# Score matmuls of the first attention cut from 128 contracted partitions to 32

## The chip, the cores and the metric

The kernel runs on one NeuronCore of a Trainium2 chip. What is measured is the device time of one launch in microseconds. A comparison of two kernels is made between runs on the same chip.

## The reference, cut to what matters

The program is a small two-layer network on a batch of 2 sequences of 1024 tokens, 256 wide: a cross attention with 16 heads of 16 features, a mixture of 8 experts, a second cross attention with 16 heads of 64, and a second mixture of 16 experts. The context has 154 rows per sequence. Only the first attention is touched:

```python
q = (Q @ Wq + bq).reshape(B, Sq, 16, 16).transpose(0, 2, 1, 3)
k = (K @ Wk + bk).reshape(B, Sk, 16, 16).transpose(0, 2, 1, 3)
scores = jnp.einsum('bhqd,bhkd->bhqk', q, k) / jnp.sqrt(jnp.float32(16))
attn = jax.nn.softmax(scores, axis=-1)
out = jnp.einsum('bhqk,bhkd->bhqd', attn, v)
```

Each score is a sum over 16 features of one head.

## The kernel before, in words

The program runs in stages, each with its own instruction streams for the engines: context (keys and values of the first attention), first attention (`attention0_stage`), routing, first experts, second attention, routing, second experts, combination. The stages follow each other; the change lies in the first attention alone.

There the 2048 tokens are cut into 16 tiles of 128. The transposed queries `qT` have the features of 8 heads on the 128 partitions (16 each) and two halves `h` side by side. They are kept as two parts, high and low, and so are the keys. A product of two such numbers is made as three: high by high, high by low, low by high, all added in the same PSUM bank (the helper `product`, whose matmul is line 152).

The keys were spread beforehand by `spread_keys`: `keys0[part]` holds, for batch, half and head, a 128 x 154 block that is zero but for that head's own 16 partitions. So a matmul of all 128 partitions of `qT` (the stationary operand, 128 queries) against the blocks of two heads (308 moving columns) gives the scores of two heads: the zeros keep the other heads out. Heads a and a+1 of such a pair lie on 32 partitions next to each other, starting at partition 0, 32, 64 or 96.

`score(t, h, b)` makes the scores of one half of the heads: two groups `g`, each with two pairs `q`, each with three products, so 12 matmuls. The two pairs of a group go to two neighbouring banks (`group_bank(g) + q`), and a group may start once the group two before it has been taken out of the banks (`shifted`). VectorE's `shift` takes the row maximum of a group (line 607) and subtracts it (line 611), ScalarE raises it (line 565), TensorE turns it (`turn`, line 473), ScalarE copies it out (line 571), TensorE weighs the values with it (`weigh`, line 484), VectorE divides (lines 639 and 641). `turn_x` (line 444) and `project_q` (line 451) prepare the queries of the next tile, `turn_o` (line 495) and `project_o` (line 501) finish the tile before, and VectorE adds the result to X (line 647).

The order on TensorE is written out by hand, in `tile`: score 0, turn_x of the next tile, turn and weigh of the last tile's half 1, score 1, project_q of the next tile, turn of half 0, turn_o of the last tile, weigh of half 0, project_o of the last tile. These streams are loops over the tiles.

A second place in the program matters for the reading: `pair_product` in the routing stage (line 1125), which multiplies once over 128 and then over 26 context rows, and the matmul behind it (line 1136).

Of the kernel before, what the change touches and what calls it, by code (L numbers as in the profile page):

```python
# [28 lines left out]
BATCH, SEQ, CTX = 2, 1024, 154  # L29
# [7 lines left out]
H0, HD0 = 16, 16  # L37
HALF_HEADS = P // HD0
HALVES = H0 // HALF_HEADS
GROUP = 4  # L40
# [97 lines left out]
def at_least(eng, sem, value):  # L138

    if not isinstance(value, int) or value > 0:  # L140
        eng.wait_ge(sem, value)
# [7 lines left out]
def product(nc, out, left, right, first, last):  # L149

    for n, (a, b) in enumerate(((0, 0), (0, 1), (1, 0))):
        ins = nc.tensor.matmul(out, left(a), right(b), start=first and n == 0, stop=last and n == 2)  # L152
    return ins
# [244 lines left out]
def attention0_stage(k):  # L398
    nc = k.nc
    k.stage_begins()  # L400
    with ExitStack() as own_memory:
        def sb(name, shape, dt=F32):
            return own_memory.enter_context(nc.sbuf_tensor(name, shape, dt))
# [5 lines left out]
        qT = [sb(f"qT_{part}", [P, HALVES, P], F32R) for part in PARTS]  # L409
# [25 lines left out]
        def group_bank(g):  # L435
            return 2 * (g % 2)

        with nc.Block() as block:
            @block.tensor
            def _(pe):  # L440
# [14 lines left out]
                def score(t, h, b):  # L455
                    if h == 0:
                        pe.wait_ge(qT_ready, t + 1)
                    for g in (2 * h, 2 * h + 1):
                        at_least(pe, shifted, 4 * t + g - 1)
                        for q in range(2):  # L460
                            a = (g % 2) * GROUP + q * 2
                            last = product(nc, k.PS[:, group_bank(g) + q, 0:2 * CTX],
                                           lambda m: qT[m][:, h, :],
                                           lambda n: k.keys0[n][:, b, h, a:a + 2, :], True, True)
                        last.then_inc(scored, 1)

                def turn(t, h):
# [37 lines left out]
                def tile(t, b, before, after):  # L505
                    score(t, 0, b)
                    if after:
                        pe.wait_ge(x_in_ready, t + 2)
                        turn_x(t + 1)
                    if before:  # L510
                        turn(t - 1, 1)
                        weigh(t - 1, 1, b_before(t, b))
                    score(t, 1, b)
                    if after:
                        project_q(t + 1)
                    turn(t, 0)
                    if before:
                        turn_o(t - 1, t + 2 if after else TILES)
                    weigh(t, 0, b)
                    if before:  # L520
                        project_o(t - 1)
# [1659 lines left out]
```

## Time and profile before

| | |
|---|---|
| median of 3 runs | 1133.43 us (1117.74, 1133.43, 1134.06) |
| the profiled execution | 1117.74 us, of which the span of the trace is 1115.9 us |
| TensorE busy in the span | 870.3 us |
| VectorE, ScalarE, GpSimd busy | 730.1, 501.9, 321.9 us |
| granted TensorE clock, mean | 0.886 of full speed |
| first attention, from its first score matmul to the next stage's first matmul | 52.90 to 274.78 us |

Busy times overlap between engines and don't add up to the span. The profiled execution is the fastest of the three; the other two are 1.4% above it. TensorE's granted clock has two levels, 1.0 (2.4 GHz) and 0.5 (1.2 GHz); a figure in between is a mean over a stretch. A matmul's duration in the trace is longer than the distance between two starts, since matmuls are pipelined: rates are read from starts.

### The profile page before, as it was taken

What the parts mean: (1) busy time and instruction counts of PE and PEld (TensorE: products, weight loads), DVE (VectorE), ACT (ScalarE), POOL (GpSimd) and SP (SyncE); (2) the same over time, 40 slices, a digit from 0 to 9 for tenths busy, and PEclk for the clock granted to TensorE, in tenths of its full rate; (3) what the DMA queues carried; (4) which work ended last, traced back from release to release, by engine and by line L of the source; (5) the groups of instructions that cost most, each with busy time, mean ns of one, the idle gap of its engine ahead of it and who ended that gap; (6) DMA issues with size and microseconds to landing.
All of it is one profiled execution on the core that took longest, in us unless ns stands there. A gap on an engine that the chain in (4) does not pass through costs nothing. (4 is left out here: it accounts for less than half of the span.)

```text
span 1115.9 us, 18760 instructions
## 1 busy us (share of the span) xinstructions
PE 870.3 (78%) x6366; PEld 806.0 (72%) x6366; DVE 730.1 (65%) x1514; ACT 501.9 (45%) x902; POOL 321.9 (29%) x276
## 2 busy tenths in 40 slices
PE   3299999998995999999236699999995003999980
PEld 2299999987555999999225688988985003999980
DVE  6776767775644577676356777777774854576645
ACT  0044444443326787787112344444442005787840
POOL 2600000000270133333135433444431470143330
PEclk8599999999997999999657899999998556999995
DMA  6910000000043667763440000000000213676626
GB/s 190 332 60 0 0 1 1 0 0 1 1 152 105 231 205 228 235 208 135 169 169 1 1 1 1 1 1 0 0 1 1 108 58 114 224 234 233 211 76 233
DMA packets 56759, 109.37 MB, mean 98 GB/s; under 512 B 18870, under 2 KB 43741, under 8 KB 49034
## 3 DMA queue, kind: packets, MB, share of 16 engines
q1 hardware_dynamic: 47306, 93.79, 25.4%
q0 software_dynamic: 4896, 9.49, 2.3%
q10 hardware_dynamic: 4512, 5.51, 1.4%
q8 instruction: 26, 0.43, 0.2%
q14 instruction: 19, 0.16, 0.0%
HBM read 85.58 MB, written 27.11 MB: 101 GB/s over the span
## 5 line engine op out<-in xcount | busy, mean ns | idle before, releaser
L924 DVE TENSOR_TENSOR e_w_low<-w_sb,e_w_high 128x2048 fp32r<-128x2048 f32 x54 | 123.6, 2288 | 105.1 <-ACT e_w_high L863 72.4
L152 PE MATMUL PS<-e_rowsT_high,e_w_high 128*128 128x256 f32 x432 | 126.4, 293 | 15.5 <-DVE e_w_low L924 12.5
L152 PE MATMUL PS<-e_rowsT_low,e_w_high 128*128 128x256 f32 x432 | 125.7, 291 | 0.0
L152 PE MATMUL PS<-e_rowsT_high,e_w_low 128*128 128x256 f32 x432 | 125.7, 291 | 0.0
L152 PE MATMUL PS<-e_w_high,e_hT_high 128*128 128x256 f32 x432 | 124.0, 287 | 0.0
L152 PE MATMUL PS<-e_w_high,e_hT_low 128*128 128x256 f32 x432 | 122.3, 283 | 0.0
L152 PE MATMUL PS<-e_w_low,e_hT_high 128*128 128x256 f32 x432 | 122.2, 283 | 0.0
L909 POOL TENSOR_TENSOR e_seen<-half_neg 128x1 f32 (+1 forms) x27 | 45.6, 1690 | 255.2 <-DVE e_y L958 255.2
L571 ACT ACTIVATE pT<-PS 128x512 f32<-128x512 f32 (+1 forms) x96 | 47.0, 524 | 115.7 <-PE PS L473 114.4
L152 PEld LDWEIGHTS PS<-e_rowsT_high,e_w_high 128*128 128x128 f32 x432 | 86.8, 201 | 16.7 <-DVE e_w_low L924 13.0
L882 ACT ACTIVATE e_h<-PS,e_b_sb 128x256 f32<-128x256 f32 x216 | 88.6, 461 | 0.1
L924 DVE TENSOR_TENSOR e_hT_low<-e_h,e_hT_high 128x512 fp32r<-128x512 f32 x108 | 70.8, 688 | 24.5 <-ACT e_hT_high L888 24.5
L152 PEld LDWEIGHTS PS<-e_rowsT_low,e_w_high 128*128 128x128 f32 x432 | 86.7, 201 | 0.0
L152 PEld LDWEIGHTS PS<-e_rowsT_high,e_w_low 128*128 128x128 f32 x432 | 86.5, 200 | 0.0
L857 ACT ACTIVATE e_w_high<-w_sb 128x2048 fp32r<-128x2048 f32 x27 | 51.5, 1909 | 73.4 <-PEq L1878 61.0
L152 PEld LDWEIGHTS PS<-e_w_high,e_hT_high 128*128 128x128 f32 x432 | 82.8, 192 | 0.0
L152 PEld LDWEIGHTS PS<-e_w_low,e_hT_high 128*128 128x128 f32 x432 | 82.8, 192 | 0.0
L152 PEld LDWEIGHTS PS<-e_w_high,e_hT_low 128*128 128x128 f32 x432 | 82.7, 192 | 0.0
L484 PE MATMUL PS<-values,pT 128*128 128x34 f32 x640 | 74.6, 274 | 0.0
L484 PEld LDWEIGHTS PS<-values,pT 128*128 128x128 f32 x640 | 73.9, 192 | 0.1
L863 ACT ACTIVATE e_w_high<-w_sb 128x2048 fp32r<-128x2048 f32 x27 | 51.6, 1910 | 46.6 <-PE PS L152 46.6
L888 ACT ACTIVATE e_hT_high<-e_h 128x512 fp32r<-128x512 f32 x108 | 68.3, 633 | 3.4
(276 smaller groups left out, 2323.1 us busy)
## 6 DMA issues: line engine op xcount, KB each, us to landing
w_sb<-in_e0w SPq DMA_DIRECT2D x30, 1024.0 KB, 6.4
w_sb<-in_e1w SPq DMA_DIRECT2D x24, 1024.0 KB, 5.7
e_rows<-slots SPq DMA_DIRECT2D x27, 257.0 KB, 6.3
slots<-zeros SPq DMA_DIRECT2D x13, 514.0 KB, 17.2
made<-zeros SPq DMA_DIRECT2D x8, 512.0 KB, 8.8
Y<-made ACTq DMA_DIRECT2D x8, 512.0 KB, 6.4
X<-in_x SPq DMA_DIRECT2D x4, 512.0 KB, 9.1
rows_out<-made SPq DMA_DIRECT2D x4, 512.0 KB, 7.9
```

The source lines that it names most:

```text
L152: ins = nc.tensor.matmul(out, left(a), right(b), start=first and n == 0, stop=last and n == 2)
L484: last = nc.tensor.matmul(k.PS[:, BANK_V, a:a + 2 * VW], pT[:, h, c, :], k.values0[:, b, h, c, :, :], start=c == 0, stop=c == CHUNKS - 1, ...
L571: nc.scalar.activation(pT[:, h, c0:c0 + m, :], k.PS[:, BANK_T + (NF * h + f) % 2, 0:m * P].rearrange("p (c q) -> p c q", c=m), ACT.Copy).t ...
L857: nc.scalar.activation(w1_parts[0][:, r, :, :], w1_sb[:, :, :], ACT.Copy).then_inc(w1_high, 1)
L863: nc.scalar.activation(w2_parts[0][:, r, :, :], w2_sb[:, :, :], ACT.Copy).then_inc(w2_high, 1)
L882: last = nc.scalar.activation(h[:, f, :], k.PS[:, q, (f - q * CPB) * W:(f - q * CPB + 1) * W], ACT.Gelu, bias=b1_sb[:, r, f:f + 1])
L888: nc.scalar.activation(hT[0][:, r, part, :], h[:, part, :], ACT.Copy).then_inc(h_high, 1)
L909: nc.gpsimd.tensor_tensor(seen[:, bass.ds(2 * i[0] + i[1], 1)], k.half_neg[:, 0:1], k.half_neg[:, 0:1], ALU.add)
L924: return nc.vector.tensor_tensor(to, of, high.bitcast(F32), ALU.subtract)
```

## The change

In `score` the helper is replaced by the matmul itself. It contracts over `pair`, the 32 partitions of the two heads, and leaves the other 96 out, whose products were zeros. The loops are swapped: the three products are outside, the two pairs inside, so that two successive matmuls work on different sets of 32 partitions and write two different banks. Count, moving columns, banks and the results are as before.

```diff
@@ -457,11 +457,13 @@
                     for g in (2 * h, 2 * h + 1):
                         at_least(pe, shifted, 4 * t + g - 1)
-                        for q in range(2):
-                            a = (g % 2) * GROUP + q * 2
-                            last = product(nc, k.PS[:, group_bank(g) + q, 0:2 * CTX],
-                                           lambda m: qT[m][:, h, :],
-                                           lambda n: k.keys0[n][:, b, h, a:a + 2, :], True, True)
+                        for n, (m, w) in enumerate(((0, 0), (0, 1), (1, 0))):
+                            for q in range(2):
+                                a = (g % 2) * GROUP + q * 2
+                                pair = slice(a * HD0, (a + 2) * HD0)
+                                last = nc.tensor.matmul(k.PS[:, group_bank(g) + q, 0:2 * CTX],
+                                                        qT[m][pair, h, :], k.keys0[w][pair, b, h, a:a + 2, :],
+                                                        start=n == 0, stop=n == 2)
                         last.then_inc(scored, 1)
```

The built program gives these matmuls a tile of the array of 32 rows by 128 columns, at row 0, 32, 64 or 96; all other matmuls of the first attention keep 128 by 128. The second matmul of `pair_product`, with 26 rows, has a tile of 32 by 128 in both kernels.

On TensorE the first two groups (heads 0 to 3 and 4 to 7) of the first tile stand in this order before; a row is one matmul, and the names are the output, the moving operand and the stationary one:

```order
L152 MATMUL PS<-keys_high,qT_high 128x308
L152 MATMUL PS<-keys_low,qT_high 128x308
L152 MATMUL PS<-keys_high,qT_low 128x308
L152 MATMUL PS<-keys_high,qT_high 128x308
L152 MATMUL PS<-keys_low,qT_high 128x308
L152 MATMUL PS<-keys_high,qT_low 128x308
```

and this way after the change, where x2 stands for the two pairs (the two groups up to the turning of the next x):

```order
L464 MATMUL PS<-keys_high,qT_high 128x308 x2
L464 MATMUL PS<-keys_low,qT_high 128x308 x2
L464 MATMUL PS<-keys_high,qT_low 128x308 x2
L464 MATMUL PS<-keys_high,qT_high 128x308 x2
L464 MATMUL PS<-keys_low,qT_high 128x308 x2
L464 MATMUL PS<-keys_high,qT_low 128x308 x2
L444 MATMUL PS<-plain_pack,xin 128x128 x2
```

The first block shows one group of six matmuls, pair 0 and then pair 1; in the second each product is made for both pairs before the next product. Nothing else has moved, on this engine or on another.

## Rows read from the trace of the kernel before

**Rows 1.** The page: span, TensorE's busy time, granted clock in 40 slices

```profile
span 1115.9 us, 18760 instructions
PE 870.3 (78%) x6366; PEld 806.0 (72%) x6366; DVE 730.1 (65%) x1514; ACT 501.9 (45%) x902; POOL 321.9 (29%) x276
PEclk8599999999997999999657899999998556999995
```

**Rows 2.** Stretches: length, busy PE, PEld, DVE, ACT, POOL, granted clock, DMA share, GB/s

```profile
173.26:186.65 13.39, 12.89 (x102) 12.12 (x101) 9.83 (x23) 5.88 (x11) 0.40 (x1) 1.00 0.00 1
186.65:199.93 13.28, 12.78 (x102) 12.11 (x101) 9.82 (x23) 5.88 (x11) 0.40 (x1) 1.00 0.00 0
52.90:274.78 221.88, 211.33 (x1591) 199.22 (x1591) 155.69 (x364) 93.63 (x176) 10.03 (x17) 0.96 0.03 13
```

**Rows 3.** Timeline of TensorE over one tile: start, us, instruction, shape, count

```profile
173.26 0.49 PE L152 MATMUL PS<-keys_high,qT_high 128*128 128x308 f32 x1
173.59 0.30 PE L152 MATMUL PS<-keys_low,qT_high 128*128 128x308 f32 x1
...
175.16 0.38 PE L444 MATMUL PS<-plain_pack,xin 128*128 128x128 f32 x2
175.38 1.04 PE L473 MATMUL PS<-plain_pack,probs 128*128 128x128 f32 x8
176.94 2.32 PE L484 MATMUL PS<-values,pT 128*128 128x34 f32 x20
179.09 0.39 PE L152 MATMUL PS<-keys_high,qT_high 128*128 128x308 f32 x1
179.31 0.30 PE L152 MATMUL PS<-keys_low,qT_high 128*128 128x308 f32 x1
...
180.86 1.06 PE L451 MATMUL PS<-xT,wq 128*128 128x128 f32 x8
181.76 1.04 PE L473 MATMUL PS<-plain_pack,probs 128*128 128x128 f32 x8
...
186.65 0.49 PE L152 MATMUL PS<-keys_high,qT_high 128*128 128x308 f32 x1
```

**Rows 4.** Waits within that tile: who for whom, us, times, longest

```profile
DVE inv L639 <- PE PS L484: 2.0, 2, 1.3
DVE X L647 <- PE PS L501: 0.5, 1, 0.5
DVE peak L607 <- PE PS L152: 0.4, 1, 0.4
```

**Rows 5.** Timeline of VectorE and ScalarE in that tile

```profile
177.38 0.86 DVE L611 TENSOR_TENSOR probs<-PS,peak 128x308 f32<-128x308 f32 x2
178.27 0.72 ACT L565 ACTIVATE probs<-probs 128x616 f32<-128x616 f32 x1
```

**Rows 6.** Timeline of TensorE in the routing stage, around the 26-row matmuls

```profile
323.47 0.38 PE L1125 MATMUL PS<-kn,vn 128*128 128x128 f32 x2
323.79 0.37 PE L1125 MATMUL PS<-kn,vn 26*128 26x128 f32 x1
324.00 0.27 PE L1125 MATMUL PS<-kn,vn 26*128 26x128 f32 x1
324.20 0.48 PE L1136 MATMUL PS<-wo,kvT 128*128 128x256 f32 x1
...
325.78 0.38 PE L1136 MATMUL PS<-wo,kvT 128*128 128x256 f32 x1
...
329.79 0.80 PE L1125 MATMUL PS<-kn,vn 128*128 128x128 f32 x4
...
331.05 0.80 PE L1125 MATMUL PS<-kn,vn 128*128 128x128 f32 x4
```

**Rows 7.** Two falls of the clock, stretches as in Rows 2

```profile
157.40:160.80 3.40, 3.40 (x14) 3.03 (x14) 1.29 (x4) 0.08 (x1) 0.00 (x0) 0.55 0.00 0
219.04:222.60 3.56, 3.56 (x17) 3.56 (x17) 2.15 (x5) 0.00 (x0) 0.00 (x0) 0.52 0.00 0
```

**Rows 8.** Timeline of TensorE in the second of these falls

```profile
219.30 0.46 PE L152 MATMUL PS<-keys_low,qT_high 128*128 128x308 f32 x1
```

## The prediction

> **What bounds the kernel now.** I read the page first: TensorE is busy for 78% of the span, more than any other engine, but unevenly over the slices [rows 1]. So the price of a change in the first attention has to be read from that stage. The stretches show it: from 52.90 to 274.78 us TensorE is busy for 211.33 of 221.88 us, and a tile in steady state takes 13.39 or 13.28 us with TensorE busy for 12.89 or 12.78 and VectorE for 9.8 [rows 2]. The timeline shows TensorE going from one step of the tile to the next without a gap that matters [rows 3], and the waits of that tile say the same from the other side: VectorE waits for TensorE for 2.0 + 0.5 + 0.4 = 2.9 us [rows 4]. So TensorE bounds this stage, and each tenth of a microsecond taken off its tile comes off the time 16 times, until VectorE's 13.39 - 2.9 = 10.5 us bind.
>
> **The matmuls.** Their number stays: 24 per tile, 384 in all. Over full 128 rows one starts every (175.16 - 173.59) / 11 = 0.143 us, or (180.86 - 179.31) / 11 = 0.141 [rows 3]. The two blocks of a tile take 1.90 and 1.77 us, together 3.67. Of this 24 x 0.142 = 3.41 is the steady rate; 0.26 is paid at the two entries, where the first matmul follows one of another kind.
>
> No row shows two matmuls on different rows of the array, so I bound the price of a round (one product, both pairs). Not below 0.142 us: each still streams 308 columns, and the fastest case is that both do it together. Not above 0.284, one after the other as now: this excludes no gain and no loss yet, since the loss comes from the switches below. Between them lies 0.215, twice the smallest distance that this stage shows between two matmuls with their weight loads: (179.09 - 176.94) / 20 = 0.108 us for matmuls of 34 columns [rows 3]. I take 0.142. The nearest row for sharing the array is none; what decides is that the two matmuls of a round have their own rows, own weights and own banks, and that weight loads are already hidden behind a running matmul: 0.142 is little more than what the 308 columns need by themselves at 2.4 GHz (0.128). Then 12 rounds take 12 x 0.142 = 1.70, and the gain is 1.71 us per tile.
>
> **The switches.** The matmuls around the blocks stay at 128 rows, so TensorE changes its tile of the array twice per block, 4 times per tile. The trace has such changes: the 26-row matmuls of the routing stage, which have a tile of 32 rows. The two 128-row matmuls start 0.38 - 0.27 = 0.11 us apart; the next matmul, of 26 rows, starts 323.79 - 323.58 = 0.21 later and lasts 0.10 longer than the one behind it (0.37 against 0.27), so 0.31 instead of 0.11: 0.20 for the way in. On the way out 324.20 - 324.00 = 0.20, and the matmul lasts 0.48 instead of 0.38: 0.30 instead of 0.11, so 0.19 [rows 6]. The loop of that stage confirms the sum: one turn takes 331.05 - 329.79 = 1.26 us, where four matmuls of 0.11 and two twice as wide (0.22) would need 0.88, so 0.38 for both ways [rows 6]. This speaks against the change: 4 x 0.2 = 0.8 us per tile. Its bounds: 0.8 if it comes on top of the entries' 0.26, and 0.8 - 0.26 = 0.54 if it takes their place. I take the middle, 0.67, since nothing says which.
>
> The Trainium skill's page TensorEngine Tiling (Array Packing), Key Properties, says that a change of the tiling mode drains TensorE, while a change of the tile alone doesn't. By that rule the trace agrees for the first half (0.19 and 0.20 us); the second half no row here shows. Without the drain the sum would be that of the rival "free switches" below.
>
> **The sum.** Per tile 1.71 - 0.67 = 1.04 us, over 16 tiles 16.6, with bounds 1.71 - 0.8 = 0.91 (14.6) and 1.71 - 0.54 = 1.17 (18.7). Against the profiled execution, 1117.74 us (1.8 more than its span), this gives 1101; against the median of the runs shown, 1133.43, it gives 1117. The profiled execution is the lowest of three and the other two lie 16 us above, a spread that the profile of one doesn't explain; I forecast by the median.
>
> **What could be late next.** Everything else in the stage keeps its price, and I charge nothing for the following waits. The third group of scores waits until VectorE has emptied the second (line 611): this ends 4.98 us into the tile (177.38 + 0.86 - 173.26), and TensorE now comes there half a block after 179.09, at 6.7 us [rows 3, 5]. With the whole gain of the first block and half of the second (1.3 us) it comes at 5.4: 0.4 us of cover left. The turn of half 0 needs ScalarE's second raise, over at 178.27 + 0.72 - 173.26 = 5.73, and TensorE gets there at 8.50, later at 6.8 [rows 3, 5]. If these covers were gone, the tile would stop shrinking, at a gain of about 1.7 us. VectorE's floor of 10.5 us is below the new 12.3. Stages after the first attention start earlier by the same amount and wait for nothing that began before.
>
> **Rivals.**
>
> *One weight load after another.* If 0.108 us is a floor for each matmul with its weights, whatever rows it uses, a round costs 0.215 and the 24 matmuls 24 x 0.108 = 2.59. Gain 3.41 - 2.59 = 0.82, less 0.67: 0.15 per tile, 2.4 us in all, so 1131. For it speaks that matmuls of 34 columns can't go faster than 0.108 [rows 3]; against it, only that these all load the same rows of the array. By the Trainium skill's page TensorE: Matmul & The Clock Gate, LDWEIGHTS (loading the stationary operand), a load takes its columns divided by 1.2 GHz, whatever the contraction; for 128 columns that is an estimate of 107 ns, which the trace's 0.108 agrees with. Whether loads for different rows overlap no run here shows.
>
> *No overlap at all.* The change then does not do what its order suggests: 0.284 per round, the switches on top. 0.67 x 16 = 10.7 us slower (8.6 to 12.8), 1144. For it speaks that no row shows sharing; against it nothing but the separate rows and banks.
>
> *Free switches.* The change of tile costs only what the entries cost today. Gain 1.71 x 16 = 27.4, 1106, which is 2.4%. Against it stand rows 6.
>
> *The clock falls more often, the end on the slower side.* In this stage the granted clock fell to its half for a stretch around 104, 158.4 and 220 us (two of the three stand in [rows 7]), each time behind a weigh block, where TensorE streams only 34 columns per 0.108 us. One fall costs 3.56 x (1 - 0.52) = 1.7 us [rows 7]. The score blocks, TensorE's densest work (a matmul of 308 columns lasts 0.30 us, 0.46 at half clock [rows 3, 8]), become shorter, so the thin part of a tile gets a larger share. There are 32 weigh blocks; ten more falls (17 us) eat up the gain, and from (22.7 + 16.6) / 1.7 = 23 more the kernel is over 2% slower; at a fall behind all of the other 29 it would be 29 x 1.7 - 16.6 = 33 us slower, 1166. Against it: the routing stage from 317 to 334 us, with narrow matmuls, two switches per 1.26 us and its own 26-row tiles, lies in a slice at nine tenths or more [rows 1], so such work does not by itself lose the clock. I expect one or two more falls and leave them in the range.
>
> **Chances and range.** Full overlap with paid switches 0.42; serial weight loads 0.24; free switches 0.15; no overlap 0.12; the clock 0.07. About 2%, some 22.7 us, is what a measurement of this kernel tells from no change. Faster by more than that needs free switches, or a full overlap whose switches cost under 0.3 us per tile: 0.15 + 0.04 = 0.19. Slower by more than that needs the clock, or no overlap with dearer switches: 0.07 + 0.02 = 0.09. Within: 0.72. The likeliest case gives 1117. The range goes down to 1098, near which full overlap lies if the runs repeat the profiled execution's level (1117.74 - 18.7 = 1099), and up to 1144, the middle of no overlap. Outside stay the clock, half of no overlap, and free switches at the lower level (1090): about 2 in 10.
>
> **What the changed profile would show.** Full overlap: two score matmuls start a few hundredths of a microsecond apart, the next two 0.14 later; a block takes about 0.85 + 0.4 us and a tile in steady state 12.3. Serial loads: starts 0.11 apart, a block near 1.7, a tile near 13.2. No overlap: starts 0.14 apart, a tile near 14.0. Switches: the first score matmul and the first one behind a block start or end about 0.2 us late; if they don't, the tile is at 11.6. VectorE's waits for TensorE shrink from 2.9 us to about 1.9, and none of TensorE's for line 611 or 565 appears. The clock: more than five falls in the stage. I would be wrong if the time of a round were set by something that neither the columns nor the weight loads show, such as the reading of two operand streams at once, or if other stages moved.

## The result, and the profile after

The changed kernel's median is 1129.92 us over 12 runs (1124.5 to 1132.87); the kernel before, timed beside it, has 1133.74 us over 12 runs (1114.23 to 1140.19). The reported ratio is 1.0121, 95% interval 1.0086 to 1.0157: 1.2% slower, less than the 2% that count as a difference here. The medians say 0.3% faster. The two figures differ because the runs of the kernel before lie in two groups, and the ratio is formed from the runs near the fastest of each kernel: the lower group before, and all runs after. Over all sessions of this study the kernel before ran 57 times: 17 runs between 1112.6 and 1119.8 us (median 1114.7), 40 between 1129.7 and 1141.7 (median 1134.4). The changed kernel ran 16 times, always between 1124.5 and 1133.2 (median 1129.2). So it is about 5 us faster than the upper group and 14.5 us slower than the lower.

The page of the changed kernel, against [rows 1]:

```profile
span 1126.9 us, 18760 instructions
PE 872.7 (77%) x6366; PEld 785.6 (70%) x6366; DVE 729.1 (65%) x1514; ACT 502.7 (45%) x902; POOL 322.1 (29%) x276
PEclk8588889888685899999857899999998556999995
```

TensorE's busy time is not smaller than before, though the score matmuls overlap. What has changed is the row of the clock: eights in the slices of the first attention (the third to the tenth, but for one nine), where [rows 1] had nines alone, and then 6, 8 and 5, where 9, 9 and 7 stood.

**One tile.** The timeline of TensorE over one tile at full clock (start, us, instruction, shape, count), against [rows 3]. The trace writes the score matmuls as 32x308; the listing of the order above has 128x308 for them.

```profile
171.04 0.20 PEld L464 LDWEIGHTS PS<-keys_high,qT_high 32*128 32x128 f32 x4 [0.33 <-issue]
171.04 0.43 PE L464 MATMUL PS<-keys_high,qT_high 32*128 32x308 f32 x4
171.29 0.32 PE L464 MATMUL PS<-keys_low,qT_high 32*128 32x308 f32 x4
171.43 0.32 PE L464 MATMUL PS<-keys_high,qT_low 32*128 32x308 f32 x4
171.74 0.44 PE L444 MATMUL PS<-plain_pack,xin 128*128 128x128 f32 x2
172.02 1.04 PE L475 MATMUL PS<-plain_pack,probs 128*128 128x128 f32 x8
...
173.58 2.32 PE L486 MATMUL PS<-values,pT 128*128 128x34 f32 x20
175.83 0.43 PE L464 MATMUL PS<-keys_high,qT_high 32*128 32x308 f32 x4
...
176.46 1.16 PE L451 MATMUL PS<-xT,wq 128*128 128x128 f32 x8
177.46 1.04 PE L475 MATMUL PS<-plain_pack,probs 128*128 128x128 f32 x8
178.74 0.44 PE L475 MATMUL PS<-plain_pack,probs 128*128 128x128 f32 x2 [0.25 <-ACT pT L573]
179.63 0.43 PE L497 MATMUL PS<-plain_pack,O 128*128 128x128 f32 x2 [0.45 <-DVE qT_low L632]
...
183.12 0.43 PE L464 MATMUL PS<-keys_high,qT_high 32*128 32x308 f32 x4
```

The count is the point. Not two but four matmuls run together (x4, 0.43 us from the first start to the last end): the two pairs of group 0 and the two of group 1, one on each quarter of the rows. The next four follow 0.25 and 0.14 us later. The program order has six matmuls of group 0 first, so those of group 1 overtake some of them. A block of 12 takes 0.70 and 0.63 us instead of 1.90 and 1.77, and the tile 183.12 - 171.04 = 12.08 instead of 13.39.

This tile is the exception, though. Stretches from one `turn_x` to the next, for this tile and the two behind it (length, busy time of each engine, granted clock, DMA):

```profile
171.74:183.83 12.09, 11.14 (x103) 9.58 (x101) 9.68 (x23) 6.08 (x11) 0.40 (x1) 1.00 0.00 1
183.83:196.99 13.16, 12.20 (x103) 10.19 (x101) 10.00 (x24) 6.08 (x11) 0.40 (x1) 0.90 0.00 0
196.99:210.48 13.49, 12.54 (x105) 10.54 (x101) 9.78 (x24) 5.96 (x11) 0.40 (x1) 0.88 0.00 0
```

Of the 13 tiles between 65 and 238 us it is the only one without time at half clock. The others take 12.7 to 13.7 us, most of them 13.5, no less than the 13.28 of a tile before. One fall of the clock costs a tile 13.5 - 12.1 = 1.4 us, about as much as the change saves in it.

**The stage.** Stretches from 64 us to the end of the attention loop, of the kernel before and of the changed one (length, busy time of each engine, granted clock, DMA):

```profile
64.00:270.00 206.00, 198.12 (x1517) 187.33 (x1516) 146.31 (x342) 89.11 (x169) 5.21 (x13) 0.98 0.00 0
```

```profile
64.00:266.00 202.00, 188.68 (x1528) 161.58 (x1526) 146.02 (x344) 90.88 (x170) 5.21 (x13) 0.89 0.00 0
```

The clock's mean falls from 0.98 to 0.89. In these stretches it is at half 3 times before and 13 times after, for 3.4 us each: 10 us at half clock against 44. The profiles of the experiments below agree. With scores over 128 rows this stage has, from 64 us on, 4 falls in the kernel before again, 4 with the order alone changed and 5 with the routing loop mended; with scores over 32 rows in both blocks of a tile it has 11 to 14 in all five. The next stage's first matmul comes at 269.4 instead of 274.8 us, 5.4 earlier.

**Behind the stage.** The routing stage loses more than that. It takes 84.3 us (269.4 to 353.7) instead of 64.5 (274.8 to 339.3). The loop of pair products, timeline of TensorE in the changed kernel:

```profile
325.64 0.70 PE L1138 MATMUL PS<-wo,kvT 128*128 128x256 f32 x2 [1.92 <-DVE kvT L1271]
326.18 0.80 PE L1127 MATMUL PS<-kn,vn 128*128 128x128 f32 x4
...
329.60 1.36 PE L1127 MATMUL PS<-kn,vn 128*128 128x128 f32 x4
...
331.90 1.36 PE L1127 MATMUL PS<-kn,vn 128*128 128x128 f32 x4
```

One turn takes 331.90 - 329.60 = 2.30 us, where [rows 6] had 1.26: the loop runs at half clock, from 327.6 us to its end. So does most of the router's loop ahead of it, from 283.2 to 300.3 us. Stretches of 283 to 300 us and of the pair loop, in the kernel before and in the changed one:

```profile
283.00:300.00 17.00, 16.10 (x114) 11.97 (x113) 7.57 (x25) 7.54 (x18) 3.00 (x1) 1.00 0.00 1
317.80:338.90 21.10, 20.28 (x97) 15.33 (x96) 7.58 (x23) 6.44 (x16) 11.89 (x11) 1.00 0.18 63
```

```profile
283.00:300.00 17.00, 17.00 (x68) 12.50 (x67) 3.19 (x15) 3.45 (x9) 0.00 (x0) 0.51 0.00 1
319.20:353.00 33.80, 31.68 (x96) 23.15 (x96) 7.53 (x23) 6.53 (x16) 13.22 (x11) 0.62 0.12 41
```

The same 96 or 97 matmuls take 33.8 us instead of 21.1. The 5.4 us won are gone at the pair loop's start (1.4 us later than before) and 14 us are lost at its end. The question for the experiments: did the change do this, or does the kernel before do it too, in the executions that the profile of before didn't show?

### The profile page after: what moved, and what is told of

It reads as the page before. It is cut to its first block and busy times, and to the rows that moved or that the text cites. A ratio compares the mean times of both kernels' runs of the same rounds, so it can differ in the third digit from the quotient of the medians.

```text
span 1126.9 us, 18760 instructions
## 1 busy us (share of the span) xinstructions
PE 872.7 (77%) x6366; PEld 785.6 (70%) x6366; DVE 729.1 (65%) x1514; ACT 502.7 (45%) x902; POOL 322.1 (29%) x276
## 6 DMA issues: line engine op xcount, KB each, us to landing
slots<-zeros SPq DMA_DIRECT2D x13, 514.0 KB, 16.6
```

## The experiments

**The kernel before, again.** No edit.

> The kernel before, unchanged. In the profile of the changed kernel the first attention ends 5.4 us earlier (next stage's first matmul at 269.4 instead of 274.8 us), but the loop of pair products in the routing stage runs at half clock (a turn 2.30 us instead of 1.27) and the first expert starts 14 us later. Theory 1 (two levels): the kernel before has the same slow loop in most of its executions. Then its runs fall in two groups, about 1115 and 1131 to 1140 us, and the mean granted clock is lower in the upper group (0.886 in the profile of the lower group, about 0.86 to 0.87 in the upper). Theory 2 (the change causes the slow loop): its clock is the same in both groups, near 0.886, and the spread has another source.

Measured: 11 runs, 4 between 1112.6 and 1119.4 us and 7 between 1129.7 and 1141.7; the mean clock is 0.884 to 0.890 in the lower group and 0.867 to 0.876 in the upper. The profiled execution, 1132.51 us, is of the upper group. Its pair loop, and the wait ahead of it:

```profile
322.20:356.80 34.60, 32.48 (x96) 23.69 (x96) 7.55 (x23) 6.55 (x16) 13.27 (x11) 0.61 0.11 40
```

```profile
328.67 0.70 PE L1136 MATMUL PS<-wo,kvT 128*128 128x256 f32 x2 [1.92 <-DVE kvT L1269]
```

Theory 1 holds. The kernel before has the same slow loop in its upper group; the profile of before, on which the prediction was built, is of the other kind. In each of the eight slow profiles without an edit to that stage a fall of the clock in the router's loop comes first; then the third turn of the pair loop waits 1.92 us instead of 0.55 for VectorE's kvT, which is behind GpSimd's roots; then the clock falls and stays down until the loop's end. The profiles without that first fall (before, and the 32 rows alone below) have neither the long wait nor the slow loop. That this chain is causal was not tested link by link.

The slow profile of before also gives the fairer comparison. Its next stage begins at 276.2 us, 6.9 later than in the changed kernel, but its time is only 3.8 us longer (1132.51 against 1128.67). Its routing stage takes 81.3 us (276.2 to 357.5) where the changed kernel's takes 84.3: the router's loop is at half clock for 6.8 us (295.6 to 302.4) in the one and for 17.1 in the other. So the changed kernel gives about 3 us back in the routing stage even against a slow execution of the kernel before. All 32-row profiles with a slow router's loop have it at half clock for 13.6 us or more; why, no run shows.

**The order alone.**

```diff
-                                pair = slice(a * HD0, (a + 2) * HD0)
+                                pair = slice(0, P)
```

> The three products outside, the two pairs inside, but contracted over all 128 partitions as before. Theory: the order alone does nothing: one matmul every 0.142 us, a block 1.90 and 1.77 us, a tile 13.3 us, first attention over at 275 us. Rival: alternating the banks itself costs or gains, then a block differs by more than 0.1 us.

Measured: 4 runs, 1136.09, 1136.05, 1136.61 and 1115.95 us: one in the lower group, three in the upper. Timeline of the second block of a tile:

```profile
179.37 0.53 PE L464 MATMUL PS<-keys_high,qT_high 128*128 128x308 f32 x2
179.74 0.45 PE L464 MATMUL PS<-keys_low,qT_high 128*128 128x308 f32 x2
...
181.16 1.05 PE L451 MATMUL PS<-xT,wq 128*128 128x128 f32 x8
```

The block takes 1.79 us, as before (1.77). The order alone does nothing at 128 rows: the profile has 4 falls in the stage, as the slow profile of before.

**The 32 rows alone.** The loops in the order of before, the contraction as in the change.

```diff
-                        for n, (m, w) in enumerate(((0, 0), (0, 1), (1, 0))):
-                            for q in range(2):
+                        for q in range(2):
+                            for n, (m, w) in enumerate(((0, 0), (0, 1), (1, 0))):
```

> 32 partitions per matmul, but the three products of a pair one after the other, so that neighbours share their rows of the array and only the change of the pair brings new rows. Theory (matmuls start in order, and one waits for its rows): a block of 12 needs 9 starts 0.142 us apart and 3 that are free, about 1.3 + 0.3 us instead of 0.70 with alternation and 1.90 before; a tile about 12.9 us instead of 12.1. Rival (queued matmuls of other rows overtake): a block is about 0.7 us as with alternation.

> 32 partitions, the three products of a pair one after the other, a second time, for the comparison with the changed kernel on the same chip. Same theories: both alike, or only this one with runs under 1115 us.

Measured: 10 runs in the first session, 1104.6 to 1132.8 us, four of them below 1116, ratio 0.9926 (0.9879 to 0.9973), of these four to the lower group of before; 4 runs in a second, 1126.2 to 1133.4. Timeline of a block at full clock:

```profile
177.58 0.44 PE L464 MATMUL PS<-keys_high,qT_high 32*128 32x308 f32 x4
177.82 0.33 PE L464 MATMUL PS<-keys_low,qT_high 32*128 32x308 f32 x4
177.96 0.33 PE L464 MATMUL PS<-keys_high,qT_low 32*128 32x308 f32 x4
178.22 1.16 PE L451 MATMUL PS<-xT,wq 128*128 128x128 f32 x8
```

The block takes 0.64 us: the same as with alternation. My theory that matmuls start in program order fell, the rival held: the second pair's first product runs beside the first pair's. So the swap of the loops is worth nothing in the block; all of the effect on it is that of the 32 rows. And where the pair loop stays at full clock (the profiled execution, 313.6 to 334.7 us), part of the gain of the first attention arrives at the end: 1115.18 us against the 1117.74 of the profile of before, with the next stage begun 4.2 us earlier. The four runs below 1116 us have a median of 1109.3, against 1114.7 of the lower group before, but two more, 1121.7 and 1125.5, lie between the groups of before, and with them the median is 1113.3; which runs had the fast loop is known for the profiled one alone.

**The changed kernel, again,** on the same chip as the second run above.

> The changed kernel again, beside the next one. In its 12 runs it never showed the lower group of times, while the kernel with the same 32-row matmuls in the other order (products inside, pairs outside) showed 1104 to 1115 us in 4 of 10 runs, and both overlap alike in the first attention. Theory (luck of the phase, which differs by chip and session): on one chip both kernels show the same groups, or none. Rival (the order of the matmuls sets it): this one stays at 1124 to 1133 us with a granted clock of 0.849 to 0.858, the other shows runs under 1115 again.

Measured: 1128.84, 1127.28, 1125.2 and 1133.24 us. In that session neither kernel had a run below 1124, and the kernel before had one in seven. The session in which the 32 rows alone had four runs below 1116 us was also the one in which the kernel before was most often in its lower group (9 of 20). That fits the theory of phase and chip; but 0 of 16 runs in the lower group, against 17 of 57 before, leaves open whether the changed kernel reaches it at all. In its profile here the pair loop again takes 33.8 us, and the first attention has 11 falls.

**The scores twice.** A loop `for again in range(2)` around the products of a group.

> Each group's scores are computed twice in succession (the second time overwrites the first with the same values), else as the change: 48 score matmuls per tile instead of 24, overlapping by rows. A block should take about 0.70 + 0.57 us, a tile 12.1 + 1.1 = 13.2 us as before the change. It asks what makes the clock fall in the first attention (about 14 falls after the change, 3 before). Theory A, TensorE's share of time in dense streaming counts, however many rows: falls go back to 3 to 7. Theory B, what counts is the work of the array (rows or columns in total), which overlapped 32-row matmuls don't raise as a full block does: 10 falls or more. The total is then 5 to 25 us above the change.

Measured: 1147.52 us (1145.7 to 1147.95), ratio 1.0301 (1.0278 to 1.0324) to the lower group of before. Its pair loop is slow, so the upper group, 1134.4, is the better measure: 1.2% above it. A tile at full clock takes 13.3 us (starts of `turn_x` at 179.41 and 192.69), as the kernel before. There are 7 falls and the mean clock of the stage is 0.93:

```profile
64.00:281.00 217.00, 208.21 (x1903) 183.84 (x1902) 147.63 (x347) 92.12 (x172) 5.21 (x13) 0.93 0.00 0
```

That lies between the change (0.89, 13 falls) and the kernel before (0.98, 3), at the edge of theory A; theory B's ten or more didn't come. Doubling the score matmuls takes away about half of the falls, but two overlapped rounds of 32 rows in the same tile time don't hold the clock as the 128-row matmuls do (30 us at half clock instead of 10). Neither theory alone says how many falls there are.

**The routing loop mended, in both kernels.** The unused rows of the second context part are set to zero once, and the pair product multiplies over all 128 partitions, so that TensorE doesn't change its tile of the array there ("mended" means this edit from here on; the waits for `padded` ahead of the copies are left out here):

```diff
+                nc.gpsimd.memset(kn[:, :, 1, :], 0.0).then_inc(padded, 1)
+                nc.gpsimd.memset(vn[:, :, 1, :], 0.0).then_inc(padded, 1)
...
-... vn[0:rows, b, j, i * P:(i + 1) * P], kn[0:rows, b, j, i * P:(i + 1) * P], ...
+... vn[:, b, j, i * P:(i + 1) * P], kn[:, b, j, i * P:(i + 1) * P], ...
```

> The kernel before with one edit in the routing stage: the context rows 26 to 127 of the second part are set to zero, so that each pair product multiplies over 128 partitions both times, and TensorE never changes its tile of the array there. Theory: a turn of the loop of pair products falls from 1.27 us by the two changes of tile, 0.38 us, to about 0.88, so 6 us less in executions where that loop runs at full clock. If the denser loop also keeps or regains the clock, the upper group of times (1131 to 1140 us) disappears or comes close to the lower; if the clock there is decided before the loop, by the 1.92 us wait ahead of it, both groups stay, some 20 us apart or less.

> The changed kernel with the same edit in the routing stage. Theory: what kept the change from paying was that loop: with it mended this kernel is faster than the mended kernel before by what the first attention gives, 4 to 6 us, and below both kernels, at about 1105 to 1120 us. Rival: the loop stays at half clock and the time is at most 6 to 9 us below the change's 1130.

Measured, on one chip, where the kernel before had 7 of 7 runs in its upper group (1129.7 to 1139.8): the mended kernel before 1116.42 us (1112.44 to 1116.99), ratio 0.9834 (0.9799 to 0.9869); the mended changed kernel 1111.08 us (1108.02 to 1115.41), ratio 0.9797 (0.9758 to 0.9836). The second is faster than both kernels of this case, as its theory said. The medians of the two mended kernels differ by 5.3 us, in the forecast 4 to 6; with four runs each, whose ranges overlap, that is not clear of the noise (the means differ by 4.2, with a 95% interval of about 5 either way). The theory that the mended kernel before would be 6 us below the lower group did not come true: it is at the level of that group (1114.7), though no run is in the upper one. Nor is the difference of 5.3 us simply what the first attention gives. Stretches of the profiles from 64 us to the end of the first attention, and of the routing stage, the mended kernel before first:

```profile
64.00:279.10 215.10, 204.77 (x1533) 192.75 (x1532) 147.49 (x347) 89.86 (x170) 5.21 (x13) 0.95 0.00 0
279.10:338.20 59.10, 56.18 (x262) 33.88 (x262) 35.54 (x98) 19.70 (x39) 34.04 (x23) 0.97 0.20 72
```

```profile
64.00:265.20 201.20, 188.38 (x1538) 163.28 (x1537) 146.61 (x347) 91.25 (x170) 5.21 (x13) 0.90 0.00 0
265.20:334.60 69.40, 65.39 (x262) 40.09 (x262) 35.50 (x98) 19.70 (x39) 35.09 (x23) 0.83 0.17 61
```

The first attention ends 13.9 us earlier, and the routing stage takes 10.3 us longer, since in the mended changed kernel the router's loop is again at half clock (281.5 to 295.2 us) and the pair loop behind it has a longer wait and a fall; in the mended kernel before neither loop falls. So only the second of these profiles shows what the mend does behind such a fall. Timeline of the mended changed kernel in the pair loop:

```profile
321.06 0.70 PE L1139 MATMUL PS<-wo,kvT 128*128 128x256 f32 x2 [2.49 <-DVE kvT L1278]
...
323.33 1.06 PE L1139 MATMUL PS<-wo,kvT 128*128 128x256 f32 x2
...
326.33 0.60 PE L1139 MATMUL PS<-wo,kvT 128*128 128x256 f32 x2
...
327.21 0.60 PE L1139 MATMUL PS<-wo,kvT 128*128 128x256 f32 x2
```

Here too the third turn waits (2.49 us) and the clock falls (a matmul pair lasts 1.06 instead of 0.60 us). But it comes back at about 326 us, 3.4 us after its fall, where in the unmended loop it stayed down for 26 us. The pair loop takes 20.0 us with this fall and 17.1 without (the mended kernel before), where the unmended one takes 34.5 and 21.5. A turn takes 327.21 - 326.33 = 0.88 us, exactly the 0.88 that the rows of before gave without the two switches. The mend does more than take the switches away: the second product now works on 128 rows instead of 26. Which of the two brings the clock back no run separates.

**The work spread.** Single groups of scores between turn and weigh, in the kernel before and in the changed one. The new order on TensorE (VectorE takes group 3 before the new queries, ScalarE raises half 1 before it copies oT, and TensorE's weigh of half 0 now stands ahead of `turn_o`):

```diff
-                    score(t, 0, b)
+                    score(t, 0, b, (0,))
...
                         turn(t - 1, 1)
+                    score(t, 0, b, (1,))
...
-                    score(t, 1, b)
+                    score(t, 1, b, (0,))
+                    turn(t, 0)
+                    score(t, 1, b, (1,))
                     if after:
                         project_q(t + 1)
-                    turn(t, 0)
+                    weigh(t, 0, b)
```

> The kernel before with its score blocks cut into single groups and put between turn and weigh, so that TensorE's thin work (turn, weigh) never stands together for more than about 2.2 us, with VectorE's and ScalarE's order matched to it. Theory (a fall of the clock comes after a long thin stretch): no fall in the first attention instead of 3 or 4, and that stage 5 us shorter, if no new wait appears. Rival (what counts is the mean over a tile): as many falls as before.

> The same cut and order with the changed, 32-partition score matmuls. A tile has four blocks of 6 instead of two of 12: 2 overlap instead of 4, and there are 8 changes of tile instead of 4, so a tile at full clock takes about 12.1 + 1.0 us. Theory of the thin stretch: the 12 to 14 falls of the changed kernel in this stage drop below 5. Rival of the mean: they stay above 8, and the stage is about 15 us longer than the change's.

Measured: 1145.73 us (1143.4 to 1148.78), ratio 1.0101 (1.0064 to 1.0139), and 1258.81 us (1246.84 to 1262.03), ratio 1.1077 (1.1017 to 1.1137), both to runs of before in its upper group. The first has 2 falls, where the kernel before has 3 to 5, and a mean clock of 0.98 (so neither its theory of none nor its rival is borne out), and new waits: a tile takes about 14.0 us (`turn_x` at 180.38 and 194.44), among them 0.47 us for oT in each. The second is the surprise, and it is the rival of the mean, far stronger than I had put it:

```profile
64.00:393.00 329.00, 321.56 (x1548) 268.67 (x1548) 152.39 (x349) 92.82 (x169) 5.24 (x13) 0.55 0.00 0
```

Timeline of TensorE in the same kernel, a weigh block:

```profile
210.21 4.32 PE L486 MATMUL PS<-values,pT 128*128 128x34 f32 x20
```

The clock is at its lower level for nearly the whole stage, and a tile takes 20.3 us (`turn_x` at 157.76 and 177.96, then 198.25). The same cut and order with 128-row matmuls kept the clock at 0.98, so it is the 32 rows in blocks of 6 that lose it here, not the order. The weigh block, at half clock, starts a matmul every 0.216 us or less (4.32 / 20) instead of 0.108.

**In between: 64 rows, or 32 rows in one block only,** both with the mended routing loop.

```diff
-                                pair = slice(a * HD0, (a + 2) * HD0)
+                                pair = slice(a * HD0 // 64 * 64, a * HD0 // 64 * 64 + 64)
```

```diff
-                                pair = slice(a * HD0, (a + 2) * HD0)
+                                pair = slice(a * HD0, (a + 2) * HD0) if h == 1 else slice(0, P)
```

> The mended routing loop, and score matmuls over 64 partitions instead of 32 (the other pair's rows are zeros in the keys), so that two overlap instead of four. A block at full clock takes 6 x 0.142 + 0.13 = about 1.0 us instead of 0.70, a tile about 12.5 instead of 12.1. Theory (the denser and longer a tile's dense part, the fewer the falls): 5 to 9 falls in the first attention instead of 11, and a total within 4 us of the 32-row kernel with the mended loop, 1111 us.

> The mended routing loop, 32-partition score matmuls in the second block of a tile alone, 128 partitions in the first. A tile at full clock takes about 12.7 us. Theory as before: 4 to 8 falls, total within 4 us of 1111; rival (each short block makes its own falls after it): about half of the 8 extra falls stay, 7, and the total is the same again, since gain and loss both are halved, about 1113.

Measured: 1137.37 us (1132.08 to 1144.51) and 1130.24 us (1127.33 to 1131.86); ratios 1.0139 (0.9981 to 1.0297) and 1.0069 (0.9938 to 1.0199), intervals wide because the kernel before has one run of seven in its lower group here; six are between 1130.4 and 1139.1. Both missed. With 64 rows two matmuls overlap, but a block at full clock takes 1.44 us (183.36 to 184.80), not the 1.0 that I expected: the two pairs of a group lie on the same 64 rows and don't overlap with each other (their matmuls start 0.14 us apart or more), and the other group's first matmul starts 0.39 us behind the block's first (183.76 against 183.36). A tile at full clock takes 13.23 us (`turn_x` at 99.25 and 112.48), about as long as before the change (13.28), and the hybrid's 12.94 (183.14 and 196.08), not 12.7. And each of the two kernels has 12 or 13 falls, some of them twice as long as the others, and a mean clock of 0.87 from 64 us to near the stage's end at 292 us. First 64 rows, then the hybrid:

```profile
64.00:289.00 225.00, 218.62 (x1542) 195.34 (x1541) 147.86 (x347) 91.07 (x172) 5.22 (x13) 0.87 0.00 0
```

```profile
64.00:288.00 224.00, 210.34 (x1533) 191.83 (x1532) 145.88 (x343) 90.29 (x170) 5.24 (x13) 0.87 0.00 0
```

They save less than the 32 rows in both blocks and lose more clock (0.87 against 0.90), so their stage ends 27 us later than that of the mended changed kernel (265.2 us, on another chip). More dense time per tile did not mean fewer falls here, though in "the scores twice" it did. What sets the number of falls, how the dense and thin parts lie in time or how much of each there is, is not settled by these runs.

## Why the prediction was wrong

The time, 1129.92 us, lies in the range (1098 to 1144), but the forecast of 1117 was of a gain of 1.5% and the ratio came out at 1.012. By its own steps:

- *TensorE bounds the stage, a tile's saving counts 16 times:* right. No engine took its place.
- *The price of a round:* wrong in the good direction. I took full overlap of two matmuls, 12 rounds per tile, 1.70 us. Four overlap, also across the two groups, which takes 6 rounds, 0.85 us. I had not considered that matmuls of the next group overtake. The rival "one weight load after another" is out: the four weight loads of a round run together, 0.20 us from the first start to the last end, so the 0.108 us is a floor only for loads of the same rows.
- *The switches:* right in kind and size. The blocks last 0.70 + 0.63 - 0.85 = 0.48 us longer than their rounds, and the steps around them have grown by 0.28 (before the first block: 1.03 instead of 0.75 us), 0.10 (before the second), 0.06 and 0.10 (behind). Together 1.02, less the 0.26 of the old entries: 0.76 us per tile, against 0.67 forecast in bounds of 0.54 to 0.80.
- *What is late next:* missed. I looked at the scores' wait for line 611 and the turn's for ScalarE, and both kept their cover. But `turn_o` waits until VectorE has taken the new queries out of the bank that both use; the last step ahead of it grew from 0.30 to 0.89 us, of which the trace names 0.45 as a wait for qT_low. The wait stands in the code (`qT_ready` in `turn_o`), and I left it out.
- *The sum of a tile:* 3.41 - 0.85 - 0.76 - 0.59 = 1.21 us, measured 1.31 (13.39 - 12.08), forecast 1.04. Near, but partly by luck: 0.85 us more from the rounds than forecast made up for the 0.59 of the missed wait. And it holds for a tile at full clock, of which there is one.
- *The clock:* this step failed first. I expected one or two more falls, charged nothing for them, and had 13 instead of 3. In 16 tiles 1.31 us make 21 us; the additional 44 - 10 = 34 us at half clock cost about half of that, 17 (or ten falls of 1.4 us, 14). What is left, 4 to 7, agrees with the 5.4 us that the stage really ended earlier. The mechanism was written down as a rival, with 10 falls as the point at which the gain is gone; its chance of 0.07 was for the side beyond 2%, and the part of it that only eats the gain had none. My evidence against it, the routing stage's own 26-row loop at full clock, was one execution's luck: the same loop ran at half clock in the second profile of the same kernel, and by their times in most of its executions (40 of 57).
- *"Stages after start earlier by the same amount and wait for nothing that began before":* this step failed too, and it decides the sign. In an execution the routing stage is either fast (64.5 us in the profile of before) or 17 to 20 us slower (81.3 and 84.3), by the clock in its two loops. The profile that I read is of the fast kind, the median that I added the gain to is of the slow kind, and I named the spread of 16 us without asking where in the program it arises. Set against executions of its own kind the change is faster by 4 to 5 us (3.8 between the two slow profiles, 5.1 between the medians), as forecast in sign and a quarter to a third of the 16.6 in size.

The rule of the Trainium skill's page TensorEngine Tiling (Array Packing), Key Properties, that a change of tiling mode drains TensorE, agrees with this case: the four switches cost 0.76 us per tile. The Trainium skill's page TensorE: Matmul & The Clock Gate, Part 3: Packing small matmuls, says that matmuls on different rows run at the same time and that they start strictly in order. The first half agrees (x4 in 0.43 us); with the second the trace of the 32 rows alone disagrees, where the second pair's matmuls ran ahead of the first pair's second product, and the measurement decides. The estimate that the prediction took from the Trainium skill's page TensorE: Matmul & The Clock Gate, LDWEIGHTS (loading the stationary operand), agrees with the distance between loads on the same rows (0.108 us); it is no floor for four on different rows, which are over 0.20 us after the first began.

Open remains what exactly makes the clock fall in the first attention, why the router's loop then stays at half clock longer than before, why the changed kernel had none of its 16 runs in the lower group, and whether the 1.92 us wait or the fall in the router's loop ahead of it starts the slow pair loop; no run took the one away without the other.

## What to carry to other kernels

Cutting a contraction to the 32 rows that matter lets four matmuls run at once, in both program orders tried here, but each change between 32 and 128 rows costs about 0.2 us, and here most of what the shorter blocks saved was lost again to more falls of the clock. So judge such an edit by all tiles, not by one that happens to run at full clock. Where runs of one kernel lie in two groups, profile one of each before adding a gain to their median: here the difference was two loops of another stage at half clock, and mending one of them (128 rows in every matmul, so no change of tile) was worth three times the change, in one session of four runs. Cut finer, the same matmuls ran at half clock for nearly a whole stage, so an edit that shortens dense work has to be checked in the row of the granted clock, not in busy time.

## What the runs showed of the hardware

- Four matmuls of 32 rows and 308 columns, each with its weight load, start within 0.03 us of each other, and the next four 0.25 and then 0.14 us later; at 128 rows one starts every 0.142 us. Of 64-row matmuls only those of different halves overlap, and a block of 12 took 1.44 us. Matmuls on other rows overtook matmuls that stood ahead of them in the program.
- A change between a tile of 128 rows and one of 32 costs about 0.2 us each way at full clock: a loop with two changes took 1.26 us a turn, and 0.88 us without them.
- One loop can run at either level of the clock in executions of the same kernel: the pair loop was entered at full clock in both profiles of the kernel before; in one it stayed there (1.26 us a turn), in the other it fell behind a wait of 1.92 us and stayed at half (2.30 us a turn) to its end, 26 us later. The same loop with 128 rows in every matmul fell behind its wait as well, and came back after 3.4 us.
- In the first attention the clock fell 3 to 5 times with score matmuls of 128 rows and 11 to 14 times with 32, for 3.4 us each; a fall cost a tile 1.6 us at 128 rows (14.89 instead of 13.28) and 1.4 at 32.
- The 0.108 us between two matmuls of 34 columns becomes about 0.21 at the lower clock.
